# One branch on TensorE around the last group, the loop and the last chunk, in place of one in each

**Profile.** One profiled execution on the slowest core, in us unless ns is written; L12 is line 12 of the kernel. 1 busy time (PEld: TensorE's weight loads), 2 busy tenths in 40 slices (PEclk: granted clock), 3 DMA queues, 4 the chain that ended last, 5 costly groups with the idle time before them and its releaser, 6 DMA issues.

```text
span 667.6 us, 11216 instructions
## 1 busy us (share of the span) xinstructions
PE 652.6 (98%) x3973; PEld 531.9 (80%) x3980; DVE 371.3 (56%) x483; ACT 206.1 (31%) x319; POOL 21.1 (3%) x35
## 2 busy tenths in 40 slices
PE   6999999999999999999999999999999999999996
PEld 4788788787887888878888788887888788887884
DVE  3877745836268261772618545285544746258366
ACT  3663331224221252212422124221422124221251
POOL 2100001000010000100001000000001000010000
PEclk8999999999999999999999999999999999999999
DMA  7684532422034220440205411153102430034202
GB/s 259 217 321 155 85 99 38 90 95 73 1 48 96 75 71 0 66 131 23 71 1 77 141 35 35 16 78 126 66 5 31 63 126 1 0 49 86 88 2 64
DMA packets 94415, 51.86 MB, mean 78 GB/s; under 512 B 75282, under 2 KB 78370, under 8 KB 94130
## 3 DMA queue, kind: packets, MB, share of 16 engines
q1 hardware_dynamic: 93826, 50.55, 29.5%
q10 hardware_dynamic: 464, 0.85, 0.4%
q0 software_dynamic: 96, 0.05, 0.1%
HBM read 41.73 MB, written 9.70 MB: 77 GB/s over the span
## 4 chain that ended last, share of the span: by engine, by line
PE 95%; DVE 1%; SPq 1%; issue 1%; DMA 1%; ACT 0%; POOL 0%; DVEq 0%; ACTq 0%
PE banks L476 47%; PE accs L476 24%; PE banks L527 4%; PE banks L528 4%; PE banks L529 4%; PE banks L567 4%; PE banks L441 2%; PE banks L539 2%; PE banks L559 1%; PE banks L558 1%; PE banks L707 1%; PE accs L707 0%; DMA mixw<-mix_w 0%; SPq L289 0%; DVE y_lo L901 0%
## 5 line engine op out<-in xcount | busy, mean ns | idle before, releaser
L476 PE MATMUL banks<-y_hi,ffn 128*128 128x512 f32 x696 | 272.6, 392 | 2.5 <-issue 1.8
L476 PE MATMUL banks<-y_lo,ffn 128*128 128x512 f32 x696 | 271.0, 389 | 0.0
L476 PEld LDWEIGHTS banks<-y_hi,ffn 128*128 128x128 f32 x696 | 130.7, 188 | 31.2 <-issue 3.7
L476 PEld LDWEIGHTS banks<-y_lo,ffn 128*128 128x128 f32 x696 | 130.7, 188 | 26.9
L476 PE MATMUL accs<-hid_hi,ffn 128*128 128x512 f32 x352 | 137.8, 392 | 0.0
L476 PE MATMUL accs<-hid_lo,ffn 128*128 128x512 f32 x352 | 137.0, 389 | 0.0
L910 DVE SCALAR_TENSOR_TENSOR hid<-banks,vecs,gated 128x512 f32<-128x512 f32 x88 | 65.1, 740 | 92.8 <-PE banks L476 92.7
L809 ACT ACTIVATE hid_hi<-hid 128x512 fp32r<-128x512 f32 x88 | 55.6, 632 | 182.2 <-DVE hid L910 161.2
L800 ACT ACTIVATE gated<-banks,vecs 128x512 f32<-128x512 f32 x88 | 60.5, 687 | 132.4 <-PE banks L476 132.1
L916 DVE TENSOR_TENSOR hid_lo<-hid,hid_hi 128x512 fp32r<-128x512 f32 x88 | 60.9, 692 | 66.8 <-ACT hid_hi L809 66.8
L476 PEld LDWEIGHTS accs<-hid_hi,ffn 128*128 128x128 f32 x352 | 66.1, 188 | 14.1
(11 more groups left out here) (138 smaller groups left out, 525.3 us busy)
## 6 DMA issues: line engine op xcount, KB each, us to landing
xc<-x_cols SPq DMA_DIRECT2D x32, 256.0 KB, 3.6
b_own<-b_split SPq DMA_DIRECT2D x128, 64.0 KB, 2.3
out<-xc SPq DMA_DIRECT2D x32, 256.0 KB, 2.1
xr<-x_rows SPq DMA_DIRECT2D x7, 1024.0 KB, 5.4
a_own<-a_split SPq DMA_DIRECT2D x64, 64.0 KB, 2.4
xc<-ffn_w SPq DMA_DIRECT2D x4, 768.0 KB, 4.2
w_stage<-ffn_w SPq DMA_DIRECT2D x3, 768.0 KB, 5.5
h<-ffn_w SPq DMA_DIRECT2D x3, 768.0 KB, 4.7
```

Source lines behind the costliest of these rows:

```text
L476: mm = pe.matmul(psum, lhs[k][exact], part if exact else part.bitcast(F32), start=first and k == 0 and part is hi[k], stop=last and k == n ...
```

**Starting point.**

| | us |
|---|---|
| median of 3 runs | 669.19 (669.14 to 669.85) |
| the profiled execution | 669.39, its span 667.6 |
| TensorE matmul busy | 652.6 (98% of the span) |
| TensorE weight load busy | 531.9 (80%), beside the matmuls |
| VectorE busy | 371.3 (56%) |
| ScalarE busy | 206.1 (31%) |
| share of TensorE in the chain that ended last | 95% |
| instruction queues' fetches | 21 packets, 0.34 MB, and 8 packets, 0.07 MB |

**Reference program.**

```python
# step 0: a matrix picked for each batch mixes its 64 rows, then a gated FFN
y   = einsum('bct,bcd->bdt', x, mix_w[idx])           # 64 x 64 matrix of the batch
g   = einsum('th,ih->ti', y, gate_w) * gate_s         # 512 -> 1408, weights -1, 0, 1
u   = einsum('th,ih->ti', y, up_w) * up_s
x   = x + einsum('ti,hi->th', silu(g) * u, down_w) * down_s
# step 1: linear + low-rank adapter of the batch, then a quantised linear
h   = einsum('btd,od->bto', x, W) + adapter(x, A[ad], Bm[ad], scalings[ad])
q_x = clip(round(h / s), -128, 127) * s               # s = absmax of the token / 127
x   = x + einsum('bsi,oi->bso', q_x, ternary(weight)) + bias
```

**Modification.** A function rest(exact) takes the group's tiles and, in the last group (tiles 8, 9 and 10), also the loop and the last chunk. TensorE takes the branch on low_bits once around all of this; inside it, each path holds a loop and a last chunk of its own without branches. The first six groups and all code of the other engines stay as they are. In the code, the path for other weights stands behind the exact path and is jumped over when that ends.

```diff
+                def rest(exact):
+
+                    tiles(exact)
+                    if i1 == TILES - 1:
+                        pe.wait_ge(w_lo_done, KD + 2)
+                        with pe.Fori(1, CHUNKS - 1) as c:
+                            chunk(c, False, exact)
+                        chunk(CHUNKS - 1, True, exact)
+
                 with pe.If(low_bits == 0):
-                    tiles(True)
+                    rest(True)
                 with pe.Else():
-                    tiles(False)
-
-            pe.wait_ge(w_lo_done, KD + 2)
-            with pe.Fori(1, CHUNKS - 1) as c:
-                with pe.If(low_bits == 0):
-                    chunk(c, False, True)
-                with pe.Else():
-                    chunk(c, False, False)
-            with pe.If(low_bits == 0):
-                chunk(CHUNKS - 1, True, True)
-            with pe.Else():
-                chunk(CHUNKS - 1, True, False)
+                    rest(False)
```

**Estimate beforehand.** TensorE was taken to bound the kernel where the change acts, its branch pauses being the cost. Pauses of 1.84 us plus slow starts of 0.6 us made 2.4 us gained, for 666.9 us, range 666.3 to 669.3.

**Outcome.** Change in run time: -0.4%.

The kernel with the change takes 667.17 us (median of 6 runs, 666.69 to 667.40), against 669.78 us for the kernel before (6 runs, 669.14 to 670.57). The ratio is 0.996, with a 95% interval of 0.9949 to 0.9971: faster by 0.3 to 0.5%. The profiled execution took 666.74 us, its span is 664.9 us (before 667.6 us).

What follows compares the result with a forecast made beforehand.

Steps and rivals of the forecast that it cites:

- both pauses: TensorE idle 1.16 us before the loop's first matmul, 0.68 us before its second pass; first-met jumps over untaken code, both removed.
- The rival: Pauses belong to entering the loop and its first way back, and stay; longer jump adds 1.16 us: 670.3 us; same 0.30, slower 0.08.
- The sum: At the loop's entry and second pass: 1.84 us of pauses plus 0.6 us of slow starts, 2.4 us gained.
- slow starts: First matmuls behind each of the two pauses run slower, about 0.3 us each, 0.6 us in all.
- The second slow start: First 48 matmuls behind the second pause took 11.17 us, against 10.88 us in the third pass.
- the longer jump behind the last chunk: After the last chunk, over all untaken code; 7.25 us of matmuls expected to cover it, else 1.16 us given back.
- Two small sums: Whole-kernel times: 666.9 us predicted, and 667.9 us if a pause at the longer jump gives back 1.16 us.

**Why the prediction was right, and where it was not.**

The main cause of the gain: TensorE no longer jumps over a long stretch of code that it does not take, at the entry of the loop and in its first pass, and so no longer stands there for code to be fetched. In the kernel before, the sequencer's records show the jump over the last group's untaken path at 4579 ns and the loop's jump, in its first pass, at 3819 ns; the matmuls queued ahead cover about 3.9 us from the moment a jump is met, the first matmul starts another 0.5 and 0.8 us after the record's end, and what is left stood as pauses of 1.16 us and 0.68 us. A 16 KB packet of the instruction queue landed 1.5 and 1.4 us before each of the two records ended. With every branch left in place and only the untaken paths emptied, the records fell to 187 and 192 ns and the kernel took 666.55 us, which is the whole gain of the change (667.17 us).

The prediction took both pauses for jumps over an untaken path, met for the first time, and not for the cost of entering or turning the loop. That holds. With the first jump put back alone, a record of 4542 ns, a pause of 1.04 us and a kernel of 668.31 us came back, and the second pass stayed without a pause; with the last group's untaken path alone emptied, the entry of the loop had no pause and the second pass had one, of 1.22 us. The same jump in the second pass of the kernel before took 180 ns. The rival, that the pauses belong to the loop and stay, is refuted by the changed kernel itself, which enters and turns the same loop without idle time. The Trainium skill, "Runtime: NRT & Kernel Launch", section "Instruction fetch mechanics", says that code comes in blocks of 16 KB and that a taken branch to code outside the fetched window stalls until its block is there. The trace agrees: the instruction queue's 21 packets move 0.34 MB, 16 KB each, two land while the sequencer stands at each of the two jumps, and none starts from 160 to 500 us, when the passes of the loop repeat without a pause.

The sum held as well. The prediction put 1.84 us of idle time and 0.6 us of slow starts, 2.4 us, and the chains show 2.45 us at these places: 1.16 us, then 0.99 us in the first pass and 0.30 us in the second. The second slow start was read and the first was taken to be like it, which held (11.18 us for the first 48 matmuls); what makes a start slow is not shown, the granted clock was 1.00 there. The two spans differ by 2.6 us: another 0.4 us lies in the start, before the changed code, and 0.15 us went back behind the last chunk. The medians differ by 2.61 us. Two small sums of the prediction do not meet: the median before, 669.19 us, less 2.4 us is 666.8 and not 666.9 us, and 666.9 us with 1.16 us given back is 668.1 and not 667.9 us; nothing hangs on them.

One step was right in its outcome and wrong in its reason, and the outcome was in part luck. The prediction let 7.25 us of matmuls cover the longer jump behind the last chunk, and put 1.16 us on it if they did not. The cover is about half of that: the sequencer met the jump at 633.1 and the matmuls ended at 637.00, 3.9 us later, while the jump took 3.56 us and the first matmul came 0.3 us behind it. So it was hidden with nothing to spare: the two matmuls behind it took 0.44 us, and 0.23 us where the untaken paths were emptied and the jump was short. With one wait ahead of it that let it be met 0.9 us before the end, 3.22 us of idle time appeared and the kernel took 671.89 us, 4.7 us more; with the same wait and a short jump it took 666.68 us. The long jump is not new with the change: before, the jump behind the last chunk, over that chunk's untaken path alone, took 3403 ns.

That this jump stays hidden is not safe either. With the last group's untaken path emptied and nothing else touched, the kernel before had the same jump behind the last chunk, 3657 ns and over before the matmuls ahead of it ended, and still TensorE stood 3.27 us there (672.65 us); with 32 matmuls added that are never executed, the pause was gone and it took 668.72 us. In the changed kernel, a shift by 80 such matmuls changed nothing (666.82 us). The times of the packets fit a second fetch: in the kernel with the pause the next 16 KB packet landed at 640.1, and the first matmul started 1.5 us later, at 641.65. That the jump landed just ahead of the end of a block would bring this about, but the shift that was meant to do the same to the changed kernel did not; the rule for the place is not settled.

**What to carry to other kernels.**

A branch costs little here: 0.06 to 0.1 us where it is not taken, 0.17 to 0.41 us for a short jump, and in the loop no pause came of it. A first jump over a long untaken path costs the sequencer 3.3 to 4.7 us, of which only what outlasts the queued matmuls shows (3.9 us of them here, 16 or 17 of 128x512). So take a branch that does not change around the loop, leave the path that is taken in one straight piece, and let the one jump that remains come where enough queued work lies ahead of it and no wait holds the sequencer back. Look at the sequencer's branch records wherever a busy engine stands and the profile names no releaser.

**What the runs showed of the hardware that was not expected.**

A pause near the end of this kernel cost more than itself. With a wait added just ahead of the jump behind the last chunk, TensorE stood 3.22 us up to 640.21, and the granted clock of 642 to 644 us was 0.50, the level of 1.2 GHz, and 1.00 in the same stretch of the changed kernel (columns: stretch, us, busy time and count of PE, PEld, DVE, ACT, POOL, granted clock, DMA share, GB/s). Of the kernel with the wait:

```profile
642.00:644.00 2.00, 2.00 (x8) 1.71 (x8) 0.00 (x0) 0.00 (x0) 0.00 (x0) 0.50 0.00 0
644.00:646.00 2.00, 2.00 (x12) 1.85 (x11) 0.22 (x1) 0.00 (x0) 0.00 (x0) 0.75 0.00 0
646.00:648.00 2.00, 2.00 (x10) 1.63 (x10) 1.22 (x3) 1.43 (x3) 0.00 (x0) 1.00 0.00 0
```

Of the changed kernel:

```profile
642.00:644.00 2.00, 2.00 (x11) 1.65 (x10) 0.69 (x1) 2.00 (x4) 0.00 (x0) 1.00 0.00 0
```

The 24 matmuls behind the last chunk, up to the start of the next product with the low part, took 645.58 - 640.21 = 5.37 us, against 640.79 - 636.97 = 3.82 us in the changed kernel: 1.55 us more, which with the 3.22 us makes 4.8 us, the difference of the two spans (the medians differ by 4.7 us). The same lowered clock (0.50) followed the 3.27 us in the kernel before with the last group's untaken path alone emptied, and with the added wait and a short jump, so without the pause, it stayed at 1.00. Behind the pauses of 1.16 us and 0.68 us of the kernel before, the granted clock stayed at 1.00.
